# Team one's last layer norm started during team two's gating, with the products on VectorE

### What does this kernel compute?

```python
y = y @ W_out + b_out
y = y[..., :H] * jax.nn.sigmoid(y[..., H:])
mu = jnp.mean(y, axis=-1, keepdims=True)
var = jnp.var(y, axis=-1, keepdims=True)
return (y - mu) / jnp.sqrt(var + 1e-05) * gamma + beta
...
scores = jnp.einsum('sp,tp->st', pe, jnp.sign(tile_sigs))
idx = jnp.argmax(scores, axis=-1)
y_all = jnp.einsum('bsd,tod->bsto', x, W) + b
...
out = jnp.take_along_axis(y_all, idx4, axis=2)[:, :, 0]
...
x = x + _L0_attn_b_ref(_layernorm(x, axis=-1), ...)
x = x + _L0_ffn_ref(_layernorm(x, axis=-1), L0_ffn_tile_sigs, L0_ffn_W, L0_ffn_b)
```

### What does the change do?

Gating and additions are functions now, and the additions of team one are woven into the gating of team two: after four gatings, VectorE adds chunk c, then gates chunk 4+c. ScalarE makes the deviations in two calls, one for each team, loading the table of exp and log and the one of gelu and tanh in between. The subtraction of the mean and the product with gamma move from POOL to VectorE. TensorE permutes a chunk of team one after each gating product of team two; ScalarE evacuates both banks of these and of the later permutations. The fourth layer's deviations are made in one call, late. POOL issues team one's gather, waits for the statistics of all chunks, adds all eight biases, then issues team two's gather. The second use of the quads has twelve buffers, one for each quad; the banks of PSUM are dealt out anew.

```diff
 W_STEP = CHUNKS + 4 - QUADS // 2
-W2_STEP = CHUNKS - 1
+HEAD = CHUNKS // TEAMS
...
         xf = take(2 * COLS).rearrange("p (k q d) -> p k q d", k=2, q=TILES)
+        quad_space = [y_quad[:, k, :, :] for k in range(4)] + [
+            v.rearrange("p (k o) -> p k o", k=QUAD) for v in (h[:, 0].rearrange("p q d -> p (q d)"), h[:, 1].rearrange("p q d -> p (q d)"),
+                                                              ek[:, 0], ek[:, 1], wkv.rearrange("p k n -> p (k n)"), states.rearrange("p k n -> p (k n)"),
+                                                              xf[:, 0].rearrange("p q d -> p (q d)"), xf[:, 1].rearrange("p q d -> p (q d)"))]
         brow = sb("brow", [2 * POS + 1, 2, 2 * D], BF16)
...
         toep_loaded = [sem(f"toep_loaded{i}") for i in range(TSLOTS)]
-        quad_stored = [sem(f"quad_stored{i}") for i in range(4)]
+        quad_stored = [sem(f"quad_stored{i}") for i in range(TEAMS * QUADS)]
...
-        def stores_of_slot(r, n):
-            return len(range(r, n, 4))
+        def buffer_of(n):
+            if n < TEAMS * QUADS:
+                return n % 4 if n < QUADS else n - 2
+            return n - TEAMS * QUADS
+        def stores_into(b, n):
+            return sum(buffer_of(m) == b for m in range(n))
...
-            return bank[1 + e if n >= CHUNKS and n % 2 else 5 + e]
+            if n < CHUNKS:
+                return bank[5 + e]
+            return bank[e if n >= CHUNKS + HEAD - 1 and n % 2 else 2 + e]
+        def quad_bank(n):
+            return bank[(7, 3)[n % 2] if n < TEAMS * QUADS else 4 + n % 2]
...
-            def sort_evac(n):
-                act.wait_ge(s["permuted0"], n + 1)
-                b = PAIR * (n % CHUNKS)
+            def sort_evac(n, e=0):
+                act.wait_ge(s[f"permuted{e}"], n + 1)
+                b = PAIR * (n % CHUNKS) + e
                 nc.scalar.copy(x_sorted[:, b // TEAM, :, :, b % TEAM].rearrange("p k s -> p (k s)"),
-                               permute_bank(n, 0)[:, 0:SLOTS]).then_inc(s["sorted_act"], 1)
+                               permute_bank(n, e)[:, 0:SLOTS]).then_inc(s[f"sorted{e}"], 1)
...
                 act.wait_ge(s["quad_done"], n + 1)
-                if n >= 4:
-                    act.wait_ge(quad_stored[n % 4], 16 * (n // 4))
+                if stores_into(buffer_of(n), n):
+                    act.wait_ge(quad_stored[buffer_of(n)], 16 * stores_into(buffer_of(n), n))
                 blocks = quad_blocks(n)
-                nc.scalar.copy(y_quad[:, n % 4, 0:len(blocks), :].rearrange("p k o -> p (k o)"),
-                               bank[7][:, 0:len(blocks) * D]).then_inc(s["quad_act"], 1)
+                nc.scalar.copy(quad_space[buffer_of(n)][:, 0:len(blocks), :].rearrange("p k o -> p (k o)"),
+                               quad_bank(n)[:, 0:len(blocks) * D]).then_inc(s["quad_act"], 1)
...
                                      ACT.Gelu_apprx_tanh, scale=1.0 / KSCALE).then_inc(s["gelu_done"], 1)
+            def ln5(part):
+                nc.scalar.preload_act_table_set("natural_log_exp_and_others")
+                act.wait_ge(s["ln5_stats"], HEAD * (part + 1))
+                r, v = (a[:, HEAD * part:HEAD * (part + 1)] for a in (rstd[4], mv[4]))
+                link(nc.scalar.activation(r, v[:, :, :, 1], ACT.Ln, bias=eps4))
+                nc.scalar.activation(r, r, ACT.Exp, scale=-0.5).then_inc(s["ln5_rstd"], 1)
             for i in range(CHUNKS + 1):
...
                     evacuate("tr5", "evac5", "w_done", i, back_to_front=True)
+                if i == HEAD + 1:
+                    ln5(0)
+                    nc.scalar.preload_act_table_set("gelu_apprx_tanh_and_others")
                 if i >= 1:
...
                     j.then_inc(s["glu_tanh"], 1)
-            nc.scalar.preload_act_table_set("natural_log_exp_and_others")
-            act.wait_ge(s["ln5_stats"], CHUNKS)
-            link(nc.scalar.activation(rstd[4][:, :, :], mv[4][:, :, :, 1], ACT.Ln, bias=eps4))
-            nc.scalar.activation(rstd[4][:, :, :], rstd[4][:, :, :], ACT.Exp, scale=-0.5).then_inc(s["ln5_rstd"], 1)
-            for i in range(CHUNKS + 3):
-                if i < CHUNKS:
-                    make_rstd(6, i, "lnf_stats", "lnf_rstd", CHUNKS + i)
-                if 0 <= i - 3 < CHUNKS:
-                    sort_evac(CHUNKS + i - 3)
-                if W2_STEP <= i < W2_STEP + QUADS // 2:
-                    quad_evac(TEAMS * QUADS + 2 * (i - W2_STEP))
+                    if HEAD < c < CHUNKS - 1:
+                        sort_evac(c + HEAD - 1, 0)
+                        sort_evac(c + HEAD - 1, 1)
+            ln5(1)
+            for k in range(HEAD + 2):
+                sort_evac(CHUNKS + HEAD - 2 + k, 0)
+                sort_evac(CHUNKS + HEAD - 2 + k, 1)
+                if 2 <= k < 2 + QUADS // 2:
+                    quad_evac(TEAMS * QUADS + 2 * (k - 2))
+            act.wait_ge(s["lnf_stats"], 2 * CHUNKS)
+            link(nc.scalar.activation(rstd[5][:, :, :], mv[5][:, :, :, 1], ACT.Ln, bias=eps1))
+            nc.scalar.activation(rstd[5][:, :, :], rstd[5][:, :, :], ACT.Exp, scale=-0.5).then_inc(s["lnf_rstd"], CHUNKS)
             for n in range(3 * QUADS, 4 * QUADS, 2):
...
-                for r in range(4):
-                    pool.wait_ge(quad_stored[r], 16 * stores_of_slot(r, (w * TEAMS + g + 1) * QUADS))
+                last = (w * TEAMS + g + 1) * QUADS
+                for n in range(last - QUADS, last):
+                    if buffer_of(n) not in [buffer_of(m) for m in range(n + 1, last)]:
+                        pool.wait_ge(quad_stored[buffer_of(n)], 16 * stores_into(buffer_of(n), n + 1))
                 for f in range(HALVES):
...
                         in_=y_dram[w][g][:, :], in_offset=bass.IndirectOffsetOnAxis(ap=slot_i[:, f:f + 1], axis=0)).then_inc(y_back[w][g], 16)
-                pool.wait_ge(y_back[w][g], 16 * HALVES)
+                if w == 0:
+                    pool.wait_ge(y_back[w][g], 16 * HALVES)
...
             pool.wait_ge(s["taps_stored"], 16)
-            for c in range(CHUNKS):
-                pool.wait_ge(s["ln5_stats"], c + 1)
-                y = z[:, PAIR * c:PAIR * c + PAIR, :, :].rearrange("p e f d -> p (e f) d")
-                link(tt(y, y, mv[4][:, c, :, 0:1].to_broadcast([P, TILES, D]), ALU.subtract))
-                tt(y, y, gam[:, :].unsqueeze(1).to_broadcast([P, TILES, D]), ALU.mult).then_inc(s["y5_scaled"], 1)
+            bring_back(1, 0)
+            pool.wait_ge(s["lnf_stats"], 2 * CHUNKS)
             for c in range(CHUNKS):
                 add_bias(CHUNKS + c)
+            bring_back(1, 1)
             for g in range(TEAMS):
-                bring_back(1, g)
+                pool.wait_ge(y_back[1][g], 16 * HALVES)
...
                 stats(5, y, c, "ln5_stats")
-            dve.wait_ge(s["ln5_rstd"], 1)
-            for i in range(CHUNKS + 3):
-                if i < CHUNKS:
-                    c = i
-                    dve.wait_ge(s["y5_scaled"], c + 1)
-                    dve.wait_ge(s["beta_added"], c + 1)
-                    y = z[:, PAIR * c:PAIR * c + PAIR, :, :].rearrange("p e f d -> p (e f) d")
-                    for q in range(TILES):
-                        j = stt(X[:, c, q, :], y[:, q, :], rstd[4][:, c, q:q + 1], X[:, c, q, :], ALU.mult, ALU.add)
-                    j.then_inc(s["x3_done"], 1)
-                    dve.wait_ge(s["x3_done"], c + 1)
-                    stats(6, X[:, c, :, :], c, "lnf_stats")
-                if 0 <= i - 3 < CHUNKS:
-                    sort_evac(CHUNKS + i - 3)
-                if W2_STEP <= i < W2_STEP + QUADS // 2:
-                    quad_evac(TEAMS * QUADS + 2 * (i - W2_STEP) + 1)
+            def add_y5(c):
+                dve.wait_ge(s["ln5_rstd"], 1 + c // HEAD)
+                dve.wait_ge(s["beta_added"], c + 1)
+                y = z[:, PAIR * c:PAIR * c + PAIR, :, :].rearrange("p e f d -> p (e f) d")
+                for q in range(TILES):
+                    i = stt(y[:, q, :], y[:, q, :], mv[4][:, c, q, 0:1], gam[:, :], ALU.subtract, ALU.mult)
+                i.then_inc(s["y5_scaled"], 1)
+                dve.wait_ge(s["y5_scaled"], c + 1)
+                for q in range(TILES):
+                    j = stt(X[:, c, q, :], y[:, q, :], rstd[4][:, c, q:q + 1], X[:, c, q, :], ALU.mult, ALU.add)
+                j.then_inc(s["x3_done"], 1)
+                dve.wait_ge(s["x3_done"], c + 1)
+                stats(6, X[:, c, :, :], c, "lnf_stats")
+            for c in range(HEAD):
+                glu(c)
+            for c in range(HEAD):
+                add_y5(c)
+                glu(HEAD + c)
+            for k in range(HEAD):
+                add_y5(HEAD + k)
+                if k < QUADS // 2:
+                    quad_evac(TEAMS * QUADS + 2 * k + 1)
             for n in range(3 * QUADS + 1, 4 * QUADS, 2):
...
                 for e in range(PAIR):
-                    former = n - 1 if n <= CHUNKS else n - 2
```

(40 more changed lines are left out.)

### What does the profiler show before the change?

How to read it: one execution, slowest core, us unless ns; L and a number is a source line. 1 busy time by engine, 2 the same in 40 slices (tenths; PEclk the granted TensorE clock), 3 DMA queues, 4 the chain that set the end, 5 groups by cost and what they waited for, 6 DMA issues and landing times.

```text
span 310.1 us, 4283 instructions
## 1 busy us (share of the span) xinstructions
PE 171.4 (55%) x1336; PEld 127.0 (41%) x1336; DVE 206.5 (67%) x708; ACT 133.8 (43%) x335; POOL 106.0 (34%) x116
## 2 busy tenths in 40 slices
PE   0205225584863979999600005995999287898000
PEld 0204103242432535789600005985887143577000
DVE  0687989899999656645247978543277899833325
ACT  2532425747548778632209694322244323323000
POOL 7030317377554231300211741000088633323040
PEclk9999999998778679999965555996799679999655
DMA  6930011120000000210899999991000000045784
GB/s 136 293 63 0 0 43 52 52 59 1 0 0 1 2 1 0 70 50 22 181 373 368 349 348 349 349 348 50 2 1 0 0 0 1 2 135 138 255 265 136
DMA packets 47253, 34.87 MB, mean 112 GB/s; under 512 B 4968, under 2 KB 46064, under 8 KB 47232
## 3 DMA queue, kind: packets, MB, share of 16 engines
q1 hardware_dynamic: 45136, 30.22, 33.1%
q0 software_dynamic: 1376, 4.26, 4.6%
q10 hardware_dynamic: 720, 0.13, 0.2%
HBM read 24.78 MB, written 8.32 MB: 107 GB/s over the span
## 4 chain that ended last, share of the span: by engine, by line
DVE 33%; PE 28%; DMA 17%; ACT 13%; issue 5%; SPq 1%; POOL 1%; DVEq 0%; POOLq 0%; ACTq 0%
DVE stat L699 6%; DMA y_dram<-y_quad 6%; DMA toep<-tap_dram 5%; PE bank L996 5%; PE bank L982 5%; PE bank L1120 5%; DVE X L924 4%; PE bank L1024 3%; ACT shared L365 3%; DVE mv L702 3%; ACT xn L365 3%; DMA z<-y_dram,slot_i 2%; DMA shared<-in_L_ffn_W 2%; PE bank L960 2%; DVE toep L246 2%
## 5 line engine op out<-in xcount | busy, mean ns | idle before, releaser
L1095 PE MATMUL bank<-x_sorted,toep 128*128 128x64 f16 x96 | 17.3, 222 | 38.6 <-DVE x_sorted L894 36.7
L582 POOL TENSOR_TENSOR X<-X,bias_nat 128x512 f32<-128x512 f32 x16 | 21.5, 1344 | 40.8 <-PE bank L982 24.2
L359 ACT ACTIVATE rstd<-mv,col 128x4 f32<-128x4 f32 x40 | 11.7, 292 | 52.8 <-DVE mv L702 52.7
L982 PE MATMUL bank<-perm,X 128*128 128x368 f32 x64 | 24.3, 532 | 10.9 <-issue 6.2
L699 DVE BATCH_NORM_STATS2 stat<-X 128x6 f32<-128x128 f32 x128 | 27.8, 279 | 0.8
L1095 PEld LDWEIGHTS bank<-x_sorted,toep 128*128 128x128 f16 x96 | 10.0, 104 | 38.9 <-DVE x_sorted L894 36.8
L982 PE MATMUL bank<-perm,shared 128*128 128x368 f32 x64 | 25.2, 545 | 0.0
L996 PE MATMUL bank<-w_sorted,x_sorted 128*128 128x128 f32 x184 | 23.1, 280 | 1.7 <-DVE x_sorted L777 1.4
L553 POOL TENSOR_TENSOR mixd<-shared 128x256 f32<-128x256 f32 x8 | 5.9, 743 | 51.5 <-ACT shared L365 51.5
L996 PEld LDWEIGHTS bank<-w_sorted,x_sorted 128*128 128x128 f32 x184 | 21.8, 191 | 3.6 <-ACT x_sorted L397 1.6
L982 PEld LDWEIGHTS bank<-perm,X 128*128 128x128 f32 x64 | 13.1, 214 | 20.9 <-issue 16.2
(11 more groups left out here) (202 smaller groups left out, 523.0 us busy)
## 6 DMA issues: line engine op xcount, KB each, us to landing
toep<-tap_dram SPq DMA_DIRECT2D x6, 2048.0 KB, 15.5
y_dram<-y_quad SPq DMA_DIRECT2D x20, 256.0 KB, 2.6
shared<-tap_dram SPq DMA_DIRECT2D x2, 2048.0 KB, 18.2
X<-in_L_attn_a_x SPq DMA_DIRECT2D x8, 256.0 KB, 5.4
out_y<-X SPq DMA_DIRECT2D x8, 256.0 KB, 2.3
w_sorted<-wT SPq DMA_DIRECT2D x23, 64.0 KB, 1.8
y_dram<-y_quad SPq DMA_DIRECT2D x4, 192.0 KB, 3.6
shared<-in_L_ffn_W SPq DMA_DIRECT2D x1, 512.0 KB, 6.3
```

The lines of the kernel that those rows point to most:

```text
L582: tt(xv, xv, bias_nat[:, :, :].unsqueeze(1).to_broadcast([P, PAIR, HALVES, D]), ALU.add).then_inc(s["biased"], 1)
L982: i = mm(permute_bank(n, e)[:, 0:SLOTS], src[:, e * HALVES + f, :], perm[:, f, :], start=(f == 0), stop=(f == 1))
L1095: mm(o, near[:, :, 0], u, start=True, stop=False)
```

### What were the times without the change?

| what | us |
|---|---|
| median of three runs | 312.76 |
| profiled execution, its own time | 311.92 |
| its span in the profile | 310.1 |
| mean granted TensorE clock | 0.841 |
| TensorE's period of one gating chunk (225.53 to 228.13) | 2.60 |
| ScalarE's one call of the deviations (L503) begins | 242.81 |
| first permutation begins (L982), after 6.21 of idle TensorE | 246.19 |
| first quad of team one begins (L996) | 269.75 |
| first quad of team two begins | 281.42 |
| team one's gather is issued (L589) | 283.68 |
| VectorE begins to add team one's rows (L799) | 292.39 |
| last store of a quad begins, and lands 4.82 later | 289.44 |
| team two's gather is issued | 295.02 |
| VectorE begins to add team two's rows | 303.11 |

### What was expected?

Bound by VectorE, then TensorE, then the last gather: stage sum 0.6 to 2 us shorter, two clock falls costing 4 to 5, likeliest 2 to 3 slower; predicted 315.0 us, range 310.3 to 318.5.

### Did it help?

The edit cost 1.6% of the run time.

The changed kernel took 317.59 us (median of 4 runs, 316.17 to 318.56), the kernel before 312.74 us (310.70 to 312.97). The ratio is 1.016, with a 95% interval of 1.012 to 1.021: slower by 1.6%. The profiled execution has a span of 316.5 us at a mean granted clock of 0.836; its own time was 318.31 us.

A forecast was written before the change was run, and what follows sets the result against it.

The forecast's parts named there:

- ScalarE's order: Each quad round: quads 1.9 us, permutation 2.7, then TensorE waits about 1.4 for evacuations ScalarE reaches only after the permutation.
- The clock decides the sign: TensorE's idle 3.1 us before the first woven permutation and 4 before the quads halve the clock; likeliest 2 to 3 slower.
- the two falls: Clock drops from 1.00 to 0.50 at TensorE's two idle gaps, on the chain; together roughly 4 to 5 us.
- The sum without the clock: Stage times through team one's last quad, its store, gather issue and eight biases; alone, a span 0.6 to 2 us shorter.
- both terms: The stage sum alone, 0.6 to 2 us shorter, and two clock falls on the chain, roughly 4 to 5 us.
- A gating chunk: With a 2.7 us permutation between two chunks' products, a gating chunk takes about 5.6 us instead of 2.6.
- The last gather: Team two's gather, behind POOL's eight biases of 1.27 us, is issued near 294.4 us, as late as before (295.0).

### Why was the prediction right, and which size it missed?

The main cause: the change brings two losses of about 7 us each, and they outweigh a gain of 8 to 10 us. The kernel went from 312.74 to 317.59 us. With the weave alone undone (all eight gatings first, then the additions and permutations) it took 310.48 us; with ScalarE's copies of the quads alone put ahead of those of the same round's permutation it took 310.62 us; with both edits it took 304.26 us. Counted from team one's last gating to the end, where the executions compare best, it is 79.4 us before, 84.1 after, 77.0 and 76.8 with one edit, and 69.6 with both. So the rest of the change (products on VectorE, biases late, more buffers) is worth 79.4 - 69.6 = 9.7 us; the weave costs 7.1 and ScalarE's order 7.3. By the medians the rest is worth 8.5 us, the weave costs 7.1, ScalarE's order 7.0 and both together 13.3. Most of the weave's cost is the clock behind two gaps that it leaves on TensorE, 5.65 us. How the gain of the rest falls to its parts was not measured.

- **The clock decides the sign: right in kind, too small in size.** The prediction said that TensorE's two idle gaps, before the first woven permutation and before team one's first quads (forecast 3.1 and 4 us, measured 3.19 and 3.90), would take the granted clock to half, and that this turns a small gain into a loss. With extra matrix products on constants in both gaps, which filled them without overrunning, the clock stayed at 1.00 behind them and the kernel took 311.79 instead of 317.59 us. This is the term that was mis-sized: the two falls were put at 4 to 5 us and cost 5.65. A permutation at the low clock was priced at 4.1 us, from a stretch of the kernel before in which two stand back to back and the clock rises before the end; the first woven one took 5.28 us, against 2.71 at full clock. At the prediction's price two permutations cost 2.8 us more, and it names no other piece; measured were 2.6 us for the first permutation, 0.4 for the transposes behind it, 1.7 for the first quads and 0.9 for the permutation behind them.
- **The sum without the clock: right.** It was forecast to be 0.6 to 2 us shorter than before. With the clock held by the extra products it is 79.4 - 78.5 = 0.9 us shorter (by the medians of executions run side by side 0.7 us, which is within the noise), and the last gather is issued 63.3 us behind team one's last gating, where the prediction's 294.4 us, counted from 230.75, is 63.7. From the sum of both terms, 2 to 4.4 us slower, the prediction took 2 to 3 as likeliest; the measured 4.85 is beyond the upper end.
- **ScalarE's order: its waits were right, its weight was not seen.** TensorE's wait for a quad's copy was put at about 1.4 us and was 1.43. The prediction had the chain from team one's last quad over its store, its gather's issue and eight biases to the last gather, and that is the chain measured (the last gather was issued 0.16 us behind the last bias). But it counted this as part of the round and never asked what a swap would give. With the quad's copy first, team one's gather was issued 49.4 instead of 56.7 us behind team one's last gating, and the end came 7.3 us earlier, as much as undoing the weave gives.
- **A gating chunk: too short.** It was put at 5.6 us with a permutation between the products; the second and the third woven permutation start 6.87 us apart, and each waits 1.56 us for ScalarE's two copies of the one before, a wait that the prediction has only in the later rounds.
- **The last gather: right by luck, as two errors cancel.** From its first issue to the first row added it was taken as before, 8.1 us, and was 8.2. The issue took 0.94 instead of 2.47 us, and the transfer 6.96 instead of 5.29.

### What carries over to other kernels?

Work woven into a stage that TensorE paces puts the other engines' latency between its products; count the gaps this leaves on TensorE, and price what follows each at half the clock for as long as the profile shows it to stay there. Where an engine serves two consumers in one round, serve first the one on which a store and a later queue hang: putting one copy of 0.6 us ahead of two of 0.8 us was worth 7 us here. When a bundle of changes comes out slower, undo its parts one by one before dropping it: here the parts that paid were worth 8 to 10 us.

### What did the runs show of the hardware?

**VectorE held off by POOL.** In the changed kernel VectorE begins to add team one's gathered rows to X (L827) while POOL runs its biases back to back. The operations of that line, shortest, median and longest in ns, and the stretch in question (its length, the busy us of TensorE, its weight loads, VectorE, ScalarE and POOL, the granted clock, the DMA engines' share and GB/s):

```profile
L827 DVE SCALAR_TENSOR_TENSOR X<-toep,rstd,X x32: 336/346/4533, 296.7 to 313.4; 128x128 f32<-128x128 f32 x32
```

```profile
295.00:300.00 5.00, 0.00 (x0) 0.00 (x0) 3.28 (x1) 0.00 (x0) 5.00 (x6) 0.80 0.84 273
```

The first addition took 4533 ns instead of 346, until POOL's last bias was over, while POOL's biases kept their 1.25 us. In the five other kernels with the late biases (the weave undone, ScalarE's order changed, both, and the two with extra products) the first addition of this line was held too, for 2.9 to 4.7 us, and ended about 0.15 us behind POOL's last bias. In the kernel before no bias runs beside these additions, and none took over 352 ns; where a single bias of 1.27 us ran beside the third layer's additions, four of those took up to 2.1 us instead of 1.1. In the changed kernel the hold moves the first stores of the output to 302.13 us, into the last gather. That is a likely reason for the gather's 6.96 us, against 5.29 before; it was not tried by itself. The Trainium skill (GPSIMD Engine Reference, Specifications) says that POOL's interfaces to SBUF are shared with VectorE, with contention for operations that have two inputs in SBUF; these additions are such, and the trace agrees.

**The clock.** A gap of 3.19 us on TensorE brought the granted clock from 1.00 to 0.50 in the changed kernel. In the kernel with the weave undone TensorE had nothing to do from 239.6 to 244.7 us, a longer gap, and the clock was still 1.00 up to 244:

```profile
242.00:244.00 2.00, 0.00 (x0) 0.00 (x0) 1.93 (x11) 1.94 (x4) 0.00 (x0) 1.00 0.00 0
244.00:246.00 2.00, 1.27 (x2) 0.84 (x3) 1.93 (x12) 0.06 (x1) 0.00 (x0) 0.65 0.00 0
```

So the clock does not fall at the same distance into each gap, and the longer gap was not the dearer one: two permutations behind it took 6.81 us instead of 5.4, while behind the gap of 3.19 us a single one took 5.28 instead of 2.7. The Trainium skill (TensorE: Matmul & The Clock Gate, What's actually happening) describes these two levels, 1.2 GHz when idle and 2.4 GHz when busy, and the trace agrees with both.

**A change of ScalarE's table.** A table load took 1.28 us, and the next activation began 1.29 us after the load did (235.05 to 236.34 us), with the activation before it ending 0.02 us ahead of the load. The Trainium skill (ScalarE: Activation LUTs, What ACT_TABLE_LOAD costs) adds a drain of 1.38 us to the load. No such time shows here; the measurement decides.
